# A two-hop graph kernel: paired transposes and products, split input loads, node work placed anew, and operands in PSUM in hop 0's loop

## What was changed

- Node rows and hop 0's results are transposed and projected two rows at a time: 128 channels fill all partitions, `V` holds the projection twice on its diagonal, and 8 (or 7) transposes and products replace 16 (or 14). The bias comes no longer from a row of ones but is copied into PSUM by ScalarE before each group (`bias_in`), and the products add to it. Hop 0's result is made in `done_x` and copied by ScalarE to the row buffer.
- The loads are on two queues, each index array cut at partition 120, with a semaphore each; VectorE's copies of the small weights go to ScalarE. The stores of pad rows come after the first node loads.
- `NODE_HALVES` puts the node half groups at other turns of the sort.
- The sorted keys are reloaded before the types are stored.
- In hop 0's loop (24 chunks) the small broadcast operands of VectorE's larger operations (`rd`, `rs`, `iota_r`, `first_end`, the node group's mean and two scales) lie in PSUM, in the free part of bank `psR[1]`.

```diff
-        w_sb = sb("w_sb", [C, 2 * C])
+        w_sb = sb("w_sb", [C, 2, 2, C])
         relT = sb("relT", [C, R])
         bias_c = sb("bias_c", [C, 1])
         bias_rep = sb("bias_rep", [C, P])
-        V = sb("V", [CO, 2 * R])
+        V = sb("V", [P, 4 * R])
+        bias_row = sb("bias_row", [P, 2 * R])
...
-        vT = sb("vT", [CO, KN * P])
+        done_x = sb("done_x", [P, 2, K, C])
+        vT = sb("vT", [P, KN // 2 * P])
...
+        kept_end, keep = psR[1][:, 0:T], psR[1][:, T:]
+        kept_rd, kept_rs, kept_iota = keep[:, 0:K], keep[:, K:2 * K], keep[:, 2 * K:2 * K + R]
+        kept_m, kept_r, kept_t = (keep[0:PN, 2 * K + R + n * KN:2 * K + R + (n + 1) * KN] for n in range(3))
+        assert T + 2 * K + R + 3 * KN <= 512
...
+        def edges_in(eng, a, n, done):
+
+            for lo, hi in ((0, PS), (PS, full)):
+                eng.dma_start(raw[lo:hi, n, :], a[lo * T:hi * T].rearrange("(p t) -> p t", t=T)).then_inc(done, 16)
+            eng.dma_start(raw[full:P, n, 0:rest], a[full * T:E].rearrange("(p t) -> p t", p=1)).then_inc(done, 16)
...
-        NODE_HALVES = [min(2 * NCN, 12 + n * 38 // 13) for n in range(14)]
+        NODE_HALVES = list(itertools.accumulate((16, 0, 3, 1, 4, 1, 4, 2, 4, 2, 4, 3, 4, 2)))
...
-            for n, a in enumerate((src, dst, etype)):
-                sp.dma_start(raw[0:full, n, :], a[0:full * T].rearrange("(p t) -> p t", t=T)).then_inc(s_load if n else s_src, 16)
-                sp.dma_start(raw[full:P, n, 0:rest], a[full * T:E].rearrange("(p t) -> p t", p=1)).then_inc(s_load if n else s_src, 16)
-            sp.dma_start(w_sb[:, :], fc_w).then_inc(s_load, 16)
-            with nc.allow_non_contiguous_dma(reason="a small transposed weight"):
-                sp.dma_start(relT[:, :], rel.rearrange("r c -> c r")).then_inc(s_load, 16)
-                sp.dma_start(bias_c[:, :], fc_b.rearrange("(c a) -> c a", a=1)).then_inc(s_load, 16)
-            sp.dma_start(sorted_keys[NPAD:NPAD + 1].rearrange("(p t) -> p t", p=1), lastkey[:, :]).then_inc(s_load, 16)
-
-            sp.dma_start(rows0[N:N + P, :], zeros[:, 0:WE]).then_inc(s_load, 16)
-            sp.dma_start(rows0[N + P:NPAD, :], zeros[0:NPAD - N - P, 0:WE]).then_inc(s_load, 16)
+            edges_in(sp, src, 0, s_src)
+            edges_in(sp, etype, 2, s_typ)
...
+            sp.dma_start(sorted_keys[NPAD:NPAD + 1].rearrange("(p t) -> p t", p=1), lastkey[:, :]).then_inc(s_pad, 16)
+            sp.dma_start(rows0[N:N + P, :], zeros[:, 0:WE]).then_inc(s_pad, 16)
+            sp.dma_start(rows0[N + P:NPAD, :], zeros[0:NPAD - N - P, 0:WE]).then_inc(s_pad, 16)
...
-            sp.wait_ge(s_sorted, 2)
-            sp.dma_start(sorted_types.rearrange("(p t) -> p t", t=SF), kinds[0:SP_, :]).then_inc(s_store, 16)
-            sp.wait_ge(s_store, 32)
+            sp.wait_ge(s_store, 16)
+            sp.wait_ge(s_pad, 48)
             sp.dma_start(key_i[:, 0:T], sorted_keys[0:NPAD].bitcast(I32).rearrange("(p t) -> p t", t=T)).then_inc(s_again, 16)
             with nc.allow_non_contiguous_dma(reason="one word for each partition"):
                 sp.dma_start(key_i[:, T:T + 1], sorted_keys[1:NPAD + 1].bitcast(I32).rearrange("(p t) -> p t", t=T)[:, T - 1:T]).then_inc(s_again, 16)
-            sp.dma_start(type_h[:, :], sorted_types.rearrange("(p t) -> p t", t=T)).then_inc(s_again, 16)
+            sp.wait_ge(s_sorted, 2)
+            sp.dma_start(sorted_types.rearrange("(p t) -> p t", t=SF), kinds[0:SP_, :]).then_inc(s_kstore, 16)
+            sp.wait_ge(s_kstore, 16)
+            sp.dma_start(type_h[:, :], sorted_types.rearrange("(p t) -> p t", t=T)).then_inc(s_kagain, 16)
...
+            def open_banks():
+
+                for n in range(2):
+                    te.matmul(psP[:, n, 0:KN // 2 * 2 * R], ones[:, :], zeros[:, 0:KN // 2 * 2 * R], start=True,
+                              stop=True).then_inc(s_v2, 1)
...
-            def products(n, parts, w, pr):
-
-                half = -(-n // 2)
+            def products(n, parts, c, pr):
+
+                w = 2 * R * c // C
                 for k in range(n):
-                    te.matmul(psP[0:parts, k // half, (k % half) * w:(k % half + 1) * w],
-                                     vT[:, k * P:k * P + parts], V[:, 0:w], start=True, stop=True)
+                    te.matmul(psP[0:parts, k // KT, (k % KT) * w:(k % KT + 1) * w], vT[0:c, k * P:k * P + parts], V[0:c, 0:w],
+                              start=False, stop=True, skip_group_check=True)
...
-                for t in range(0, KN, KT):
+                for t in range(0, KN // 2, KT):
                     for k in range(t, t + KT):
-                        last = te.transpose(psT[0:C, t // KT, (k - t) * P:(k - t) * P + PN], xs[0:PN, j % 2, k, :],
-                                            ident[0:PN, 0:PN])
+                        last = te.transpose(psT[:, t // KT, (k - t) * P:(k - t) * P + PN],
+                                            xs[0:PN, j % 2, 2 * k:2 * k + 2, :].rearrange("p k c -> p (k c)"), ident[0:PN, 0:PN])
                     last.then_inc(s_ntr, 1)
...
-                if j > 0:
-                    pe.wait_ge(s_nb, j)
-                products(KN, PN, 2 * R, s_npr)
+                pe.wait_ge(s_pre, j + 1)
+                products(KN // 2, PN, 2 * C, s_npr)
...
-            pe.wait_ge(s_mat, 1)
+            pe.wait_ge(s_v2, 5)
...
-                transposes(lambda k: rowO[:, b, k, 0:CO], K, P, CO, s_tr)
+                transposes(lambda k: done_x[:, b, 2 * k:2 * k + 2, :].rearrange("p k c -> p (k c)"), G, P, 2 * C, s_tr)
                 pe.wait_ge(s_trc, j + 1)
-                if not (isinstance(j, int) and j == 0):
-                    pe.wait_ge(s_out, j)
-                products(K, P, 2 * R, s_pr)
+                pe.wait_ge(s_pre, NCN + 1 + j)
+                products(G, P, 2 * C, s_pr)
...
+            act.wait_ge(s_clean, 1)
+            edges_in(act, dst, 1, s_dst)
+            for n in range(2):
+                act.dma_start(w_sb[:, :, n, :], fc_w.rearrange("o (h c) -> o h c", h=2)).then_inc(s_wts, 16)
+            with nc.allow_non_contiguous_dma(reason="a small transposed weight"):
+                act.dma_start(relT[:, :], rel.rearrange("r c -> c r")).then_inc(s_wts, 16)
+                act.dma_start(bias_c[:, :], fc_b.rearrange("(c a) -> c a", a=1)).then_inc(s_wts, 16)
             act.wait_ge(s_const, 18)
+            act.wait_ge(s_set, 9)
+            act.wait_ge(s_bc, 3)
+            sc_.copy(V[0:C, 0:2 * R], psM[0:C, 0:2 * R]).then_inc(s_v2, 1)
+            sc_.copy(V[C:P, 2 * R:4 * R], psM[C:P, 0:2 * R]).then_inc(s_v2, 1)
+            sc_.copy(bias_row[:, R:2 * R], psM[:, 2 * R:3 * R]).then_inc(s_v2, 1)
+            act.wait_ge(s_v2, 5)
+
+            def bias_in():
+
+                sc_.copy(psP[:, :, 0:KN // 2 * 2 * R].rearrange("p n (k r) -> p n k r", r=2 * R),
+                         bias_row[:, :].unsqueeze(1).unsqueeze(1).to_broadcast([P, 2, KN // 2, 2 * R])).then_inc(s_pre, 1)
+            bias_in()
...
-                sc_.copy(rowO[:, b, :, B0:WE].rearrange("p (n k) r -> p n k r", n=2),
-                         psP[:, :, 0:K // 2 * 2 * R].rearrange("p n (k r) -> p n k r", r=2 * R)).then_inc(s_out, 1)
+                for n in range(2):
+                    k0, k1 = 2 * KT * n, min(2 * KT * (n + 1), K)
+                    last = sc_.copy(rowO[:, b, k0:k1, B0:WE],
+                                    psP[:, n, 0:(k1 - k0) * 2 * R].rearrange("p (k r) -> p k r", r=2 * R))
+                last.then_inc(s_out, 1)
+                act.wait_ge(s_out, j + 1)
+                bias_in()
...
-                        copies(s_tr, j * NB, s_trc, K, vT, P, s_act, CO)
+                        act.wait_ge(s_v, j + 1)
+                        if not static:
+                            act.wait_ge(s_dump[b], 16 * i)
+                        sc_.copy(rowO[:, b, :, 0:C], done_x[:, b, :, :]).then_inc(s_act, 1)
+                        copies(s_tr, j * NB, s_trc, G, vT, P, s_act, 2 * C)
...
-            dve.wait_ge(s_src, 32)
-            dve.wait_ge(s_load, 16 * 10)
+            dve.wait_ge(s_src, 48)
...
+            dve.wait_ge(s_dst, 48)
...
-            def node_centre(j, b, i):
+            def node_centre(j, b, i, kept):
 
                 X = xr[0:PN, b, :, 0:C]
                 dve.wait_ge(s_x2[b], 32 * (i + 1))
                 link(ve.tensor_reduce(m, X, AX.X, ALU.add))
-                ve.scalar_tensor_tensor(xc[0:PN, b, :, :], wide(m, KN, C, PN), 1.0 / C, X, ALU.mult, ALU.subtract).then_inc(s_cen, 1)
+                if kept:
+                    link(ve.tensor_scalar(kept_m, m, 1.0, None, ALU.mult))
+                ve.scalar_tensor_tensor(xc[0:PN, b, :, :], wide(kept_m if kept else m, KN, C, PN), 1.0 / C, X,
+                                        ALU.mult, ALU.subtract).then_inc(s_cen, 1)
...
-            def node_rows(j, b):
-
-                link(ve.tensor_tensor(xr[0:PN, b, :, 0:WT], xr[0:PN, b, :, 0:WT], wide(r, KN, WT, PN), ALU.mult))
```

(117 more changed lines are left out.)

12 lines of the change are left out of this document (2 added, 10 removed).

## The computation

```python
def _agg(ent, rel, head, tail, etype, fc_w, fc_b):
    a_input = jnp.concatenate([ent[head], ent[tail]], axis=-1)
    e_input = jnp.sum((a_input @ fc_w.T + fc_b) * rel[etype], axis=-1)
    e = jax.nn.leaky_relu(e_input, negative_slope=0.2)
    m = jax.ops.segment_max(e, head, num_segments=n)
    exp_e = jnp.exp(e - m[head])
    denom = jax.ops.segment_sum(exp_e, head, num_segments=n)
    alpha = exp_e / denom[head]
    agg = jax.ops.segment_sum(ent[tail] * alpha[:, None], head, num_segments=n)
    return agg + ent

ent = x
for _ in range(2):
    ent = _agg(ent, rel, src, dst, etype, fc_w, fc_b)
    ent = ent / jnp.maximum(jnp.linalg.norm(ent, axis=-1, keepdims=True), 1e-12)
out = layernorm(x + ent)
```

## Baseline

| | before |
|---|---|
| time, median of 3 | 2773.24 us (2767.93 to 2774.14) |
| profiled execution's own time | 2761.95 us |
| span of its trace | 2759.6 us |
| busy: VectorE, GpSimd, TensorE, ScalarE | 1848.7, 1819.8, 1210.8, 856.7 us |
| granted TensorE clock, mean | 0.562 of full speed |
| first gather of hop 0 starts | 385.7 us |
| last chunk of hop 0 starts on its gathered rows | 1526.3 us |

### One profiled run, no edit

The page is one execution under the profiler, slowest core; times in us unless marked ns, Lnnn a source line. Parts: engine busy times, 40 slices in busy tenths (PEclk is TensorE's granted clock), DMA queues, the critical chain, the costliest instruction groups (busy, mean ns, idle before and its releaser), DMA issues. The chain is left out here.

```text
span 2759.6 us, 22941 instructions
## 1 busy us (share of the span) xinstructions
PE 1210.8 (44%) x4597; PEld 812.7 (29%) x4597; DVE 1848.7 (67%) x3677; ACT 856.7 (31%) x1585; POOL 1819.8 (66%) x1607
## 2 busy tenths in 40 slices
PE   4587823544444443443446435443443433433300
PEld 3577711222222221221224323232222222222200
DVE  5968865566467556557566578776776776776663
ACT  2233205555466455545532211111111111111111
POOL 1000037777777777777777178777777777777776
PEclk8565555555555555555556556656656556556555
DMA  2333333534544543544533232221221222221210
GB/s 69 91 107 109 103 77 84 135 102 122 131 120 105 136 123 99 135 119 100 134 102 118 69 110 88 85 89 55 86 87 57 86 78 65 87 76 53 61 46 13
DMA packets 91815, 255.95 MB, mean 93 GB/s; under 512 B 31782, under 2 KB 39047, under 8 KB 91771
## 3 DMA queue, kind: packets, MB, share of 16 engines
q1 hardware_dynamic: 41403, 183.66, 21.7%
q0 software_dynamic: 50368, 71.78, 12.2%
HBM read 157.76 MB, written 102.23 MB: 94 GB/s over the span
## 5 line engine op out<-in xcount | busy, mean ns | idle before, releaser
L572 POOL DMA_INDIRECT area<-rows,gi x1176 | 1346.9, 1145 | 399.0 <-issue 375.5
L620 POOL DMA_INDIRECT out<-area,place x392 | 456.8, 1165 | 119.4 <-issue 119.4
L765 PE MATMUL psR<-area,row_t 128*98 128x512 f16 (+1 forms) x896 | 300.6, 501 | 477.5 <-DVE area L1191 424.5
L670 PE MATMUL psP<-V,vT 65*125 65x40 f32 (+1 forms) x1586 | 317.7, 388 | 103.4 <-ACT vT L831 90.2
L670 PEld LDWEIGHTS psP<-V,vT 65*125 65x125 f32 (+1 forms) x1586 | 310.4, 305 | 121.8 <-ACT vT L831 101.4
L765 PEld LDWEIGHTS psR<-area,row_t 128*98 128x98 f16 x896 | 141.2, 173 | 631.8 <-DVE area L1191 437.6
L748 PE MATMUL psR<-area 128*128 128x392 f16 x392 | 198.7, 507 | 285.8 <-ACT area L872 245.8
L908 ACT ACTIVATE area<-area 128x896 f32<-128x896 f32 x84 | 79.8, 950 | 581.6 <-DVE area L1270 428.4
L1333 DVE TENSOR_TENSOR sc<-area 128x280 f32<-128x280 f32 x28 | 12.7, 452 | 356.7 <-DMA area<-rows,gi 356.6
L895 ACT ACTIVATE ex<-dl 128x28 f32<-128x28 f32 x56 | 12.6, 226 | 748.8 <-DVE dl L1354 748.8
L872 ACT ACTIVATE area<-iota_h,half_hi 128x392 f16<-128x392 f16 x392 | 237.4, 606 | 0.0
(11 more groups left out here) (269 smaller groups left out, 2277.5 us busy)
## 6 DMA issues: line engine op xcount, KB each, us to landing
rows<-area SPq DMA_DIRECT2D x50, 787.5 KB
area<-tail_digits SPq DMA_DIRECT2D x28, 896.0 KB
rows<-area SPq DMA_DIRECT2D x28, 735.0 KB, 3.6
area<-rows SPq DMA_DIRECT2D x28, 735.0 KB, 4.3
area<-rows SPq DMA_DIRECT2D x25, 787.5 KB
area<-rows,gi POOLq DMA_INDIRECT x1176
head_xs<-area SPq DMA_DIRECT2D x28, 448.0 KB, 2.5
area<-head_xs SPq DMA_DIRECT2D x28, 448.0 KB, 5.1
```

The source lines that it names most:

```text
L572: pool.indirect_dma_start(out=to[:, b, k, 0:tab.shape[1]], out_offset=None, in_=tab, in_offset=bass.IndirectOffsetOnAxis(ap=gi[:, b, n, k: ...
L620: pool.indirect_dma_start(out=out, out_offset=bass.IndirectOffsetOnAxis(ap=place[:, b, k:k + 1].bitcast(U32), axis=0), in_=rowO[:, b, k, 0 ...
L670: te.matmul(psP[0:parts, k // half, (k % half) * w:(k % half + 1) * w], vT[:, k * P:k * P + parts], V[:, 0:w], start=True, stop=True)
L765: te.matmul(psR[g % 2][0:HH, 0:w], row_t[:, n, c, :], hot_lo[:, c, 4 * g * P:4 * g * P + w], start=c == 0 and n == 0, stop=c == HB - 1 and ...
```

## Timing with the edit

New time over old: 0.9461, so faster.

The changed kernel takes 2621.28 us (median of 8 runs, 2620.39 to 2622.88) against 2771.85 us for the kernel before on the same chip (2765.45 to 2775.21): ratio 0.9461, 95% interval 0.945 to 0.9472, or 150.6 us less. The two profiled executions, whose spans are 2759.6 and 2617.9 us, differ by 141.7 us: the profiled execution of the kernel before, 2761.95 us, was quicker than all its timed ones, and no trace shows where the other 9 us of the measured gain lie. All that follows on places in time is read from these two.

A forecast was written before the change was run, and what follows sets the result against it. The prediction took the sort on VectorE to bound the kernel up to the first gather, and GpSimd's gathers in both hops. Gains of 15 + 45 + 2 + 70 = 132 us gave 2641 us, range 2600 to 2690 us.

The forecast's parts named there:

- an earlier start of the sort: Setup: VectorE starts with the heads alone instead of waiting 21.2 us for every load and store; 13 to 17 us back.
- waits inside it: Sort: paired node work on TensorE, its halves in long gaps between turns, cuts VectorE's 56.4 us of waits; 40 to 50 us back.
- the reload: Setup: overlapping the reload of the keys with the types gives some 2 us.
- hop 0: Hop 0's loop: PSUM operands spare gathers about 3 us a chunk, 72 us over 24 chunks; 60 to 75 us gained.
- The way to a slower kernel: Hop 0: PSUM operands and ScalarE copies make VectorE the bound at some 44 us a chunk; about 2800 us; slower: chance 0.03.

## Review

### Why the prediction was right, and where its sizes were off

The prediction was 2641 us with a range of 2600 to 2690 us, from a gain of 132 us: 15 for an earlier start of the sort, 45 for waits inside it, 2 for the reload, 70 in hop 0. Measured were 2621 us, and direction and range held. That the sum came so near is partly luck: up to the first gather 62 us were predicted and 83.5 us measured, in hop 0 70 us and 54.6 us, and these errors offset each other.

**The main cause.** The path to the end is the sort on VectorE up to the first gather, and GpSimd's gathers from there on. The change shortened the first by 83.5 us (first gather at 302.2 us, before 385.7 us) and hop 0 by 54.6 us (1084.7 us, before 1139.3 us). In hop 0 it is the operands in PSUM, worth 46.7 us: with the same operands in an SBUF tile, and nothing else changed, hop 0 took 1131.4 us and the kernel 2664 us. In the sort it is the waits for turns, 56.4 us before and none after, and the start, 23.3 us earlier.

**Hop 0: right mechanism, one term missed; 70 us predicted, 54.6 us measured.** I said that a gather takes 0.94 us alone but 1.76 us beside a VectorE operation with two SBUF operands, and that the operations that get a PSUM operand account for about 3 us a chunk of this, 72 us in 24 chunks. The gathers' busy time fell by 67.6 us (882.9 to 815.3 us), and putting the operands back into SBUF raised it by 62 us, so this reading of the timeline held. What the prediction did not say is which gather is hit: beside the multiply of node rows with its scale in SBUF, the gather that was already running kept 0.94 to 0.95 us in 25 of 25 cases, and the one that started while the multiply ran took what was left of it and 0.81 to 0.82 us. The Trainium skill, "SBUF — State Buffer", section "Who interferes with whom", says that a DVE instruction with two SBUF inputs contends with a GpSimd instruction that reads SBUF, and one with at most one SBUF input, outside the 2-port modes, does not. The traces agree: 1.79 us beside the node rows' multiply with its scale in SBUF, 0.95 us with the scale in PSUM. Missed was what the faster gathers ran into: GpSimd stands still at every 112th gather of hop 0, for as long as the chunk's gathers take to land and 0.4 to 0.5 us. With gathers that finish earlier against the same bulk stores they landed 4.3 to 6.4 us late in place of mostly 1.6 to 2.8 us, and the stalls grew from 19.3 to 32.0 us: 12.7 of the 67.6 us were given back. When the stores were issued only after the next chunk's gathers had landed, the stalls summed to 12.5 us and the kernel took 2606 us.

**The clock is not the cause.** TensorE's granted clock was at full speed (2.4 GHz) through nearly all of hop 0 after the change, mean 0.98, against 0.51 (about 1.2 GHz) before, and it is tempting to credit it. With the node work at its old places the clock fell to 0.50 by 150 us and hop 0 took 1085.3 us; with uncut loads it was 0.50 from 200 us, VectorE waited for no turn and hop 0 took 1085.4 us. The changed kernel has 1084.7 us. Nor is the clock a mark of the kernel: of the ten executions of the changed kernel on record nine had a mean of 0.80 and one of 0.57, and that one took 2621.2 us like the others. With either clock hop 0 takes the same time, so TensorE is not on its path.

**The turns of the sort: 45 us predicted, 56.4 us measured.** I named pairing and places together and left some waits standing. With paired work at the old places 15.0 us of waits remained, with unpaired work at the new places 20.2 us, with both none. Either alone does two thirds to three quarters of the work, so the parts don't add. The kernel before with only its node work moved took 2727.8 us, 40 us less.

**The start: 15 us predicted, 23.3 us measured, and for the wrong reason.** I took VectorE's 21.2 us of idle time, which the waits put down to the last store of zero rows, for the price of waiting for all transfers. With VectorE made to wait again for all loads, weights and zero rows, it started only 4.8 us later and the kernel took 2622.5 us, 1.2 us more, which is within the noise. With the cut at partition 120 taken out of the three loads, the first step of the sort came at 32.4 us in place of 12.9 us and the kernel took 2639.5 us, 18.3 us more. A load over 127 partitions ran packet after packet (127 at 66 ns are 8.4 us by one queue alone), held SyncE's next issue for 7.7 us in the kernel before, and delayed all that stood behind it; waiting for the last one only showed that. The Trainium skill, "DMA: Bandwidth & Descriptors", section "Why a DMA increments its semaphore by 16 and not by 1", gives 127 partitions as a case that puts all on one engine, because the number of engines must divide the partitions. The trace agrees in pace: on two queues the 127 packets of an uncut load start over 15.5 us, those of a cut one within 1.9 us; which engine a packet ran on was not read.

**The reload of the keys ahead of the types** gave 2.8 us where 2 were predicted; it was read from the two traces and not tried alone. **The way to a slower kernel** that I named, a VectorE chain of 44 us a chunk from PSUM operands and new ScalarE copies, did not come about: the operations take the same time in either memory (1.57 us and 1.57 us for the node rows' multiply), and VectorE still waits 297 us for gathered rows.

**Open.** With its operands in SBUF the changed kernel's hop 0 was still 7.9 us shorter than before, 5.4 us of it in the gathers' busy time and 2.5 us in the stalls, and seam and hop 1 gave 3.6 us; pairing and the lighter ScalarE work there were not tried alone. Nor was the cut with all loads on one queue, so what the second queue gives by itself is not shown. Why the stall comes at every 112th gather of hop 0, and not in hop 1, was not settled.

### What to carry to other kernels

Where GpSimd issues the gathers that bound a loop, look for gathers that take longer than the shortest, and at what VectorE does beside them: a small broadcast operand kept in unused PSUM took away four of seven such gathers in a chunk. The gather to look for is the one that starts while the VectorE operation runs. Ask then what the faster gathers will meet, here bulk stores whose place in the loop had become wrong by a few us. When a wait names the last of several transfers, look at how long each one's issue took and how many partitions it spans before you blame the wait.

### What was not expected of the hardware

- Indirect gathers in hop 0 stall GpSimd once in 112, for 2.0 us when they land promptly and up to 6.8 us when they do not; in hop 1, where gathers and indirect writes alternate, no such stall shows.
- Two queues did not run two 127-partition loads side by side: each started 16 packets in 2 us, while one queue alone started 30 to 32 in the kernel before.
- TensorE's granted clock is not fixed by the kernel. In the changed kernel's trace it stays at 2.4 GHz up to 1333 us, but one of its ten executions had a mean of 0.57 in place of 0.80, and four of the five variants of it that were run show both values among their four executions. Every recorded execution with unpaired work had 0.56 to 0.57. In this kernel it cost nothing.
